# A graph network's gathers: ScalarE fetches some of the rows in three layers

### What does this kernel compute?

```python
h = relu(layernorm(x)); h[0] = mask_embed
for i in range(3):
    agg = segment_sum(h[src], dst, N) / deg
    z = agg @ Wl[i] + b[i] + h @ Wr[i]
    z = batchnorm(z)                        # by stored mean and variance
    h = (relu(z) if i != 2 else z) + h
x = x + h
S = relu(layernorm(x))[src]
msgs = where(rel == r, relu(relu(S @ W[r].T + b[r]) @ W[r].T + b[r]))
gates = segment_sum(msgs, dst, N) @ W_ih.T + b_ih + b_hh
i, f, g, o = split(gates)
hn = sigmoid(o) * tanh(sigmoid(i) * tanh(g))
out = x + relu(relu(hn @ W1.T + b1) @ W2.T + b2) @ W3.T + b3
```

### Which lines change?

ScalarE fetches some chunks row by row, as SyncE does: 11 chunks of layer two, 5 of layer three and 5 of layer four (one in 63, 125 and 125). GpSimd leaves them out. The rows of a chunk are fetched over several tiles in blocks of eight: for every tile one block before ScalarE's next wait for TensorE, and three (layer two) or one (layers three and four) behind the tile's store, in layer three behind `act_y1`. Their slots lie in scratch space, four for layer two and two for the others, so the ring and the scratch become one tensor. The table of offsets gets one row for each layer.

```diff
+OWN_BLOCKS = {1: (1, 3), 2: (1, 1), 3: (1, 1)}
+OWN_SLOTS = {1: 4, 2: 2, 3: 2}
+OWN_SEMS = 4
+BLOCK = 8
...
+    every = ceil(P / BLOCK / sum(OWN_BLOCKS[L]) * PER_TILE)
...
-        ring = sb("ring", [P, RPAD * W])
+        both = sb("both", [P, RPAD * W + 3840])
+        ring = both[:, 0:RPAD * W]
...
                     for c in range(R if L == 0 else 0, CHUNKS):
-                        if c in ROW_CHUNKS:
+                        if c in by_rows(L):
                             continue
...
+            def own_rows(L, t, u0, u1):
+                nodes, table = (N, (x, H[1], H[2])[L]) if L < LAYERS else (2 * N, MSG)
+                flat = table.rearrange("(a n) d -> a (n d)", a=1).bitcast(U8)
+                for u in range(u0, u1):
+                    at = (t * sum(OWN_BLOCKS[L]) + u) * BLOCK
+                    m, p0 = at // P, at % P
+                    if m >= len(OWN_CHUNKS[L]):
+                        return
+                    at0 = own_at[L][m % OWN_SLOTS[L]]
+                    if p0 == 0 and m >= OWN_SLOTS[L]:
+                        a.wait_ge(s_agg, L * TILES + last_reader(OWN_CHUNKS[L][m - OWN_SLOTS[L]]) + 1)
+                    _, rows = nc.values_load_multi_w_load_instructions(
+                        sidx_own[L][m:m + 1, L // LAYERS, p0:p0 + BLOCK], engines=(mybir.EngineType.Activation,),
...
+                    for e in range(BLOCK):
+                        a.dma_start(scr[p0 + e:p0 + e + 1, at0:at0 + D].bitcast(U8),
+                                    flat[:, bass.ds(rows[e], 4 * D)]).then_inc(s_own[m % OWN_SEMS], 16)
+            def rows_in_wait(L, t):
+                if L in OWN_CHUNKS:
+                    if t == 0:
+                        all_stored(a, L)
+                    own_rows(L, t, 0, OWN_BLOCKS[L][0])
+            def rows_behind(L, t):
+                if L in OWN_CHUNKS:
+                    own_rows(L, t, OWN_BLOCKS[L][0], sum(OWN_BLOCKS[L]))
...
                         act_turned(a, L, k, q)
+                        rows_in_wait(L, t)
...
                             act_y1(a, t)
+                            rows_behind(L, t)
...
                             store_rows(a, H[L + 1], Hs[:, t * D:(t + 1) * D], t, stored(t))
+                            rows_behind(L, t)
...
                             store_rows(a, out, ot[:, q, :], t, stored(t))
+                            rows_behind(L, t)
...
                 step(v.memset(slot_of[:, c:c + 1], row_slot(m) * W))
+            for i in OWN_CHUNKS:
+                for m, c in enumerate(OWN_CHUNKS[i]):
+                    step(v.memset(slot_of[32 * i:32 * i + 1, c:c + 1], RPAD * W + own_at[i][m % OWN_SLOTS[i]]))
...
+                            own_landed = len([r for r in OWN_CHUNKS.get(L, []) if r <= c])
+                            if own_landed > own_waited:
+                                pe.wait_ge(s_own[(own_landed - 1) % OWN_SEMS], own_count(L, own_landed - 1))
+                                own_waited = own_landed
-                            i = pe.matmul(ps[q][0:TN, 0:n], onehot[:, q, j, :], ring[:, bass.ds(offs[j], n)],
+                            i = pe.matmul(ps[q][0:TN, 0:n], onehot[:, q, j, :], both[:, bass.ds(offs[j], n)],
```

More of the change, by code:

```diff
@@ L41 @@
 FROW0 = RPAD - FG
+PER_TILE = E / P / TILES
+SPREAD, SLACK = 0.05, 2.0
 ROWS_EVERY, ROWS_FROM = 44, 70
@@ L44, with own_last, own_begin, own_chunks @@
 NRC = len(ROW_CHUNKS)
+OWN_BLOCKS = {1: (1, 3), 2: (1, 1), 3: (1, 1)}
+OWN_SLOTS = {1: 4, 2: 2, 3: 2}
+OWN_SEMS = 4
+BLOCK = 8
+def own_last(L, m):
+    return ((m + 1) * P // BLOCK - 1) // sum(OWN_BLOCKS[L])
+def own_begin(L, m):
+    return m * P // BLOCK // sum(OWN_BLOCKS[L])
+def own_chunks(L):
+    every = ceil(P / BLOCK / sum(OWN_BLOCKS[L]) * PER_TILE)
+    for c0 in range(every, CHUNKS):
+        cs = list(range(c0, CHUNKS - J - 12, every))
+        if all(s_high(own_last(L, m) + 2) + J <= c and c not in ROW_CHUNKS for m, c in enumerate(cs)):
+            break
+    u = OWN_SLOTS[L]
+    assert all(last_reader(cs[m - u]) <= own_begin(L, m) for m in range(u, len(cs)))
+    return every, cs
 ROW_SEMS = 8
 LU = 4
-PER_TILE = E / P / TILES
-SPREAD, SLACK = 0.05, 2.0
 assert TN * TILES == N and FGROUPS * FG <= CP and FROW0 * W >= TILES * W and LASTE < P
@@ L94, in rows_sem, with gathered @@
     return (g + shift(L) // GRP) % (R // GRP) if g < MAIN else R // GRP + g - MAIN
-def gathered(cs):
-    return 16 * len([c for c in cs if c not in ROW_CHUNKS])
+def gathered(L, cs):
+    return 16 * len([c for c in cs if c not in by_rows(L)])
 def rows_count(L, c):
     mine = rows_sem(L, c)
-    return sum(gathered(cs) for i in range(L + 1) for g, cs in enumerate(GROUPS_OF)
+    return sum(gathered(i, cs) for i in range(L + 1) for g, cs in enumerate(GROUPS_OF)
                if rows_sem(i, cs[0]) == mine and (i, g) <= (L, GROUP_OF[c]))
@@ L112, in slot, with own_count @@
     return row_slot(ROW_CHUNKS.index(c)) if c in ROW_CHUNKS else (c + shift(L)) % R
+def own_count(L, m):
+    return sum(16 * P for i in OWN_CHUNKS for r in range(len(OWN_CHUNKS[i]))
+               if r % OWN_SEMS == m % OWN_SEMS and (i, r) <= (L, m))
 def row_count(L, m):
@@ L136, in last_reader, with by_rows @@
     return max(t for t in range(TILES) if s_low(t) <= c)
+OWN_EVERY = {i: own_chunks(i)[0] for i in OWN_BLOCKS}
+OWN_CHUNKS = {i: own_chunks(i)[1] for i in OWN_BLOCKS}
+def by_rows(L):
+    return ROW_CHUNKS + OWN_CHUNKS.get(L, [])
 def freed_by(L, c):
@@ L184, in gnn @@
         dstf = sb("dstf", [P, CP])
-        poff = sb("poff", [R // 2 + 1, TILES * JP], I32)
+        poff = sb("poff", [32 * LAYERS + 1, TILES * JP], I32)
         srow = sb("srow", [1, TILES], I32)
         flags = sb("flags", [1, 1], I32)
-        ring = sb("ring", [P, RPAD * W])
+        both = sb("both", [P, RPAD * W + 3840])
+        ring = both[:, 0:RPAD * W]
         Hs = sb("Hs", [P, TILES * D])
@@ L203, in gnn @@
         usc = sb("usc", [P, 2, 2, LU])
-        sidx = sb("sidx", [NRC, 2, P], I32)
+        sidx = sb("sidx", [32 * 3 + len(OWN_CHUNKS[3]), 2, P], I32)
+        sidx_sp = sidx[0:NRC, :, :]
+        sidx_own = {i: sidx[32 * i:32 * i + len(OWN_CHUNKS[i]), :, :] for i in OWN_CHUNKS}
         lns = sb("lns", [TN, XB, 6])
         lnm = sb("lnm", [TN, XB, 3])
-        scr = sb("scr", [P, 3840])
+        scr = both[:, RPAD * W:RPAD * W + 3840]
         def cut(at, n):
@@ L224, in gnn @@
         late_src = cut(LG * HEADS * TN, 4 * LG * TN).rearrange("p (i c n) -> p i c n", i=4, n=TN)
-        edge_row = [cut(2300 + 40 * k, HEAD).bitcast(I32) for k in range(2)]
+        edge_row = [cut(2262 + HEAD * k, HEAD).bitcast(I32) for k in range(2)]
+        own_at = {i: [(0 if i == 1 else 2320) + D * u for u in range(OWN_SLOTS[i])] for i in OWN_SLOTS}
         src_rel, is_late = cut(2400, HEAD), cut(2440, HEAD)
@@ L252, in gnn @@
         jrow = scr[0:1, 2 * CP + 1020:2 * CP + 1020 + 450]
-        slot_of = wrel[0:R // 2 + 1, :, :, :].rearrange("p r k n -> p (r k n)")[:, 0:CHUNKS].bitcast(I32)
+        slot_of = wrel[0:32 * LAYERS + 1, :, :, :].rearrange("p r k n -> p (r k n)")[:, 0:CHUNKS].bitcast(I32)
         assert 2 * CP + 1470 <= 3840 and TILES * BLOCKS == 350
@@ L312, in gnn @@
         s_row = [sem(f"s_row{u}") for u in range(ROW_SEMS)]
+        s_own = [sem(f"s_own{u}") for u in range(OWN_SEMS)]
         s_dv = sem("s_dv")
@@ L603, in _ @@
             general = flag_of(sp)
-            sp.wait_ge(s_sidx, 2)
+            sp.wait_ge(s_sidx, 5)
             with sp.If(general == 0):
@@ L616, in _ @@
                             _, rows = nc.values_load_multi_w_load_instructions(
-                                sidx[m:m + 1, L // LAYERS, p0:p0 + 16], engines=(mybir.EngineType.SP,),
+                                sidx_sp[m:m + 1, L // LAYERS, p0:p0 + 16], engines=(mybir.EngineType.SP,),
                                 min_val=0, max_val=(nodes - 1) * 4 * D,
@@ L744, in _ @@
                 e0 = (ROWS_FROM + 1 - ROWS_EVERY) * P
-                a.dma_start(sidx[:, k, :], of[e0:e0 + NRC * ROWS_EVERY * P]
+                a.dma_start(sidx_sp[:, k, :], of[e0:e0 + NRC * ROWS_EVERY * P]
                             .rearrange("(m c e) -> m c e", c=ROWS_EVERY, e=P)[:, ROWS_EVERY - 1, :])\
                     .then_inc(s_sidx_in, 16)
+                for i, cs in OWN_CHUNKS.items():
+                    e0 = (cs[0] + 1 - OWN_EVERY[i]) * P
+                    if k == 0 or i == LAYERS:
+                        a.dma_start(sidx_own[i][:, k, :], of[e0:e0 + len(cs) * OWN_EVERY[i] * P]
+                                    .rearrange("(m c e) -> m c e", c=OWN_EVERY[i], e=P)[:, OWN_EVERY[i] - 1, :])\
+                            .then_inc(s_sidx_in, 16)
             a.wait_ge(s_e_src, 48)
@@ L791, in units @@
                     unit_rows(u)
+            def own_rows(L, t, u0, u1):
[11 more added lines that the diff above has]
+                        sidx_own[L][m:m + 1, L // LAYERS, p0:p0 + BLOCK], engines=(mybir.EngineType.Activation,),
```

(20 more changed lines are left out.)

### Where does the old version spend its time?

The page is one execution under the profiler, slowest core; times in us unless marked ns, Lnnn a source line. Parts: engine busy times, 40 slices in busy tenths (PEclk is TensorE's granted clock), DMA queues, the critical chain, the costliest instruction groups (busy, mean ns, idle before and its releaser), DMA issues.

```text
span 3863.4 us, 60347 instructions
## 1 busy us (share of the span) xinstructions
PE 3024.5 (78%) x12911; PEld 2257.0 (58%) x12911; DVE 1367.7 (35%) x3866; ACT 887.3 (23%) x2117; POOL 2899.7 (75%) x3076
## 2 busy tenths in 40 slices
PE   4576777766777777777788899888988777778787
PEld 3455555555654555555566666666666665566665
DVE  7787777776211111111222222222222222222221
ACT  4665555554000000000011111111111111111111
POOL 7777777777777777777777777777777777777775
PEclk7888888888888888888899999999999989998888
DMA  8444444444444444444444444444444444444443
GB/s 204 115 116 116 115 116 116 116 115 114 131 115 115 115 115 115 116 115 114 116 122 128 128 129 128 130 128 128 131 126 115 115 115 115 115 115 114 115 115 90
DMA packets 218251, 464.60 MB, mean 120 GB/s; under 512 B 68190, under 2 KB 113208, under 8 KB 217894
## 3 DMA queue, kind: packets, MB, share of 16 engines
q0 software_dynamic: 146880, 401.28, 36.4%
q10 hardware_dynamic: 44032, 41.56, 3.5%
q1 hardware_dynamic: 26982, 17.85, 1.9%
HBM read 428.43 MB, written 32.00 MB: 119 GB/s over the span
## 4 chain that ended last, share of the span: by engine, by line
POOL 73%; issue 24%; PE 2%; DMA 1%; ACT 0%; DVE 0%; ACTq 0%; POOLq 0%; DVEq 0%
POOL ring L673 73%; PE ps L1346 1%; DMA ring<-msg_dram,idx 0%; PE pC L448 0%; PE pD L457 0%; PE pB L433 0%; DMA ring<-h_dram,idx 0%; PE pB L466 0%; PE pD L458 0%; DMA idx_first<-in_src_dram 0%; PE pE L483 0%; PE pE L482 0%; ACT scr L520 0%; DMA ring<-in_x_dram,idx 0%; DMA msg_dram<-scr 0%
## 5 line engine op out<-in xcount | busy, mean ns | idle before, releaser
L1346 PE MATMUL ps<-ring,onehot 128*125 x7200 | 2056.8, 427 | 516.0 <-DMA ring<-h_dram,idx 278.9
L1346 PEld LDWEIGHTS ps<-ring,onehot 128*125 128x125 f32 x7200 | 1394.3, 208 | 1005.7 <-issue 816.8
L673 POOL DMA_INDIRECT ring<-h_dram,idx x1472 | 1391.8, 946 | 448.9 <-issue 448.6
L673 POOL DMA_INDIRECT ring<-in_x_dram,idx x757 | 716.7, 947 | 230.8 <-issue 230.8
L673 POOL DMA_INDIRECT ring<-msg_dram,idx x736 | 697.8, 948 | 224.5 <-issue 223.1
L1016 DVE SCALAR_TENSOR_TENSOR onehot<-dstf,bound,pI 128x2250 f32<-128x2250 f32 x200 | 511.6, 2558 | 40.7 <-issue 40.7
L489 ACT COPY tT<-pA 128x500 f32<-128x500 f32 (+1 forms) x200 | 104.0, 520 | 1499.0 <-PE pA L426 1497.9
L781 ACT ACTIVATE ring<-ring,usc 128x256 f32<-128x256 f32 x782 | 401.8, 588 | 27.7 <-DVE usc L1055 27.6
L544 DVE TENSOR_SCALAR aggn<-ps,rdeg 125x256 f32<-125x256 f32 x150 | 72.6, 484 | 858.7 <-PE ps L1346 857.0
L1034 DVE BATCH_NORM_STATS2 ust<-ring 128x6 f32<-128x256 f32 x782 | 279.7, 412 | 149.3 <-DMA ring<-in_x_dram,idx 88.8
L426 PE MATMUL pA<-ident,aggn 125*128 125x125 f32 x400 | 96.5, 331 | 262.9 <-DVE aggn L544 262.2
(11 more groups left out here) (171 smaller groups left out, 2199.6 us busy)
## 6 DMA issues: line engine op xcount, KB each, us to landing
ring<-h_dram SPq DMA_DIRECT2D x4352, 1.0 KB
ring<-in_x_dram SPq DMA_DIRECT2D x2176, 1.0 KB
ring<-msg_dram SPq DMA_DIRECT2D x2176, 1.0 KB
ring<-h_dram,idx POOLq DMA_INDIRECT x1472, 2.8
ring<-in_x_dram,idx POOLq DMA_INDIRECT x757, 2.8
ring<-msg_dram,idx POOLq DMA_INDIRECT x736, 2.8
h_dram<-Hs ACTq DMA_DIRECT2D x100, 112.0 KB
msg_dram<-scr ACTq DMA_DIRECT2D x50, 224.0 KB
```

The lines of the kernel that those rows point to most:

```text
L673: g.indirect_dma_start(ring[:, at:at + D], None, table, bass.IndirectOffsetOnAxis(idx[:, c:c + 1], 0))\
L1346: i = pe.matmul(ps[q][0:TN, 0:n], onehot[:, q, j, :], ring[:, bass.ds(offs[j], n)], start=(j == 0 and (L == 0 or t >= HEADS)), stop=(j == ...
```

### How long did it take before?

| | |
|---|---|
| time, median of 3 runs | 3866.43 us (3864.33 to 3867.5) |
| the profiled execution: time, span | 3865.24 us, 3863.4 us |
| busy: TensorE, GpSimd | 3024.5 us (78%), 2899.7 us (75%) |
| busy: VectorE, ScalarE | 1367.7 us (35%), 887.3 us (23%) |
| chain of waits: GpSimd, issue, TensorE | 73%, 24%, 2% |
| DMA | 464.60 MB, mean 120 GB/s |
| DMA queue of the gathers | 146880 packets, 401.28 MB |

### Did it help?

The kernel now needs 0.67% less time.

The changed kernel took 3838.61 us (median of 6 runs, 3835.89 to 3840.53) against 3865.29 us for the kernel before beside it: a ratio of 0.9933, 95% interval 0.9922 to 0.9943, so 26.7 us less. Its profiled span is 3836.1 us, 27.3 us shorter than that of before.

The account below looks back on a forecast made before the run. GpSimd's gathers were taken to pace the kernel: 21 removed at 1.25 us save 26.3 us, ScalarE's fetching hides in its waits, and set-up and layer ends may take back 1 to 2 us. Forecast 3841 us, range 3836 to 3859.

Parts of the forecast that it names:

- GpSimd's gathers pace the kernel from first to last: Where the change acts: one gather every 1.25 us, other waits only a few microseconds; 21 gathers removed give 26.3 us.
- ScalarE's fetching would hide in its idle time: Layers two to four: 13.5 us fits waits of 18.4; blocks of 3.4 us fit waits of 4.7, 4.3 and 3.7.
- The forecast of 13.5 us for 32 rows: ScalarE in a layer two tile: 32 rows at SyncE's 0.42 us each, index loading included, take 13.5 us.
- The room left on ScalarE in a tile of layer two: Layer two: ScalarE waits 18.4 us per copy, store issues take under 1 us, rows 13.5; about 4 us left.
- the strongest way to the other side: Layer two: 32 rows take some 20 us, 44 tiles lose 75 us, time about 3915 us; chance of slower overall 0.11.
- rows that cost some 20 us a tile: Layer two, slower case: ScalarE's blocks cost much more than SyncE's or queues slow each other; a tile takes about 21 us.
- the 19.3 us that it took for a tile before: Layer two: the tile time assumed without the slowdown, against about 21 us in the slower case.
- the two queues might slow each other: ScalarE's and SyncE's row fetching: one of two ways that 32 rows would take some 20 us in layer two.
- the 1 to 2 us forecast as lost: Set-up and layers' ends: some twenty more small VectorE operations, and shifts, may take back 1 to 2 us.

### Why was the prediction right?

The main cause of the measured 26.7 us is the number of gathers that GpSimd no longer makes: 21, at 1.25 us each, 26.3 us. That the time agrees with this sum to 0.4 us is in part luck, as the last point below says.

- That GpSimd's gathers pace the kernel from first to last, and that each one taken away is worth its full 1.25 us, held. Left out without any other engine fetching their rows, the 21 gathers gave a ratio of 0.9932 (0.9915 to 0.9948); with ScalarE fetching them it is 0.9933. With ScalarE fetching in layer two alone, that layer shrank by 13.6 us, 11 gathers' worth.
- That ScalarE's fetching would hide in its idle time held. With the rows fetched and the gathers kept, the ratio was 0.9996 (0.9987 to 1.0006). The forecast of 13.5 us for 32 rows was near: 2.74 us for the first eight and 10.31 for the other 24, and with the gaps before them, 0.25 and 1.02 us, 14.3 us.
- The room left on ScalarE in a tile of layer two, forecast as about 4 us, was mis-sized. A tile comes every 18.85 us (14 of them from 1191.02 to 1454.94 us), and ScalarE needs 17.6 us for one, as the eight tiles from 1032.70 to 1173.86 us show, in which it was behind after issuing twelve loads of weights and biases: 1.2 us are left. The forecast counted the issues and left out the wait between the first block and the store, 1.6 us on average in those eight tiles; the rest is the rows' 14.3 us or more in place of 13.5. With one block of eight more, 40 rows a tile, the kernel took 90.5 us more than before, with 103.9 us of GpSimd waiting for ring slots. So the loss that the prediction named as the strongest way to the other side, a layer two paced by ScalarE's tile, is real, and this change stays just short of it; the reason given there, rows that cost some 20 us a tile, was not met, and the 19.3 us that it took for a tile before were 19.0 (48 tiles from 1003.60 to 1916.12 us).
- That the two queues might slow each other does not show: a row's issue on SyncE in layer two took 0.224 us on average before and 0.226 after (median 0.220 in both); on ScalarE the median was 0.235 us. The Trainium skill's page "Perfetto Trace Analysis" (section "Per-instruction lifecycle: what the profiler-reported window actually captures") describes a lock on a shared generator of descriptors, whose wait would stand in that figure; no such wait shows here.
- Of the 1 to 2 us forecast as lost, none was lost in the set-up, since layer two begins at 967.1 us in both. By the last gather 23.8 of the 26.3 us were gained, so 2.5 us were lost in layers three and four. At layer four GpSimd's waits for stored messages rose from 0.5 to 3.1 us. With the gathers left out and nothing fetched this wait was 0.3 us and the whole 26.3 us were gained by the last gather, so in these traces the loss comes with the fetching. What in ScalarE's tiles delays the messages is left open.
- What the change lost there it got back behind the last gather: from its start to the end of the span it was 25.8 us before and 22.3 after, 3.5 less. That is luck, since the work there is the same, and in the four runs on the other chip this tail was 23.3 to 24.8 us. Most of it is TensorE's clock: from the second group of four matmuls after the last awaited gather the same 36 matmuls kept TensorE busy for 7.7 us before, at a granted clock of 0.63 (a mean of its two levels, 1.2 and 2.4 GHz), and for 5.0 us after, at 1.00 (2.4 GHz). In the stretch ahead of them TensorE had been busy for 9.26 of 14.0 us and 9.30 of 14.9 us, so these rows give no reason why the clock fell in the one and not in the other.

The Trainium skill's page "Perfetto Trace Analysis" (section "DMA Optimizations") says that spreading DMAs over the engines that can issue them may help where making descriptors is the limit. The traces agree with the advice: GpSimd's issue was the limit at a DMA share of 0.39 to 0.44, and moving 21 of its DMAs gave 26.7 us. That making descriptors is what fills the 1.25 us of a gather, no run here shows.

### What carries over to other kernels?

Where one engine's issue of DMAs paces the whole kernel, as here, work taken off it counts in full, at busy time plus issue gap, and the gain is the number of instructions times that. The engine that takes the work over can pay a lot: here 128 row fetches, 16 blocks of 3.4 us or 55 us of ScalarE, for each 1.25 us of GpSimd. What must be counted is that engine's whole tile, its in-order waits included, because past its period the excess is lost in every tile: with 1.2 us to spare layer two lost nothing, and with 22.0 us needed where a tile came every 18.8, the kernel took 90.5 us more than before.

### What was not expected?

A stall of TensorE can be large and free: with rows both fetched and gathered it waited 57.2 us for ScalarE in layer two, and the time was that of before (ratio 0.9996); GpSimd, with the ring's 64 slots ahead of it, waited 0.9 us for slots. And two chips differed by 0.25% on the kernel before (3865.29 and 3874.91 us), nearly all of it in GpSimd's pace, 1.2505 and 1.2534 us a gather.
